# Folding an output projection into the next attention's weights, with batch turns written out

## The diff under test

The weights of the output projection are multiplied into those of the second attention's q, k and v at the start of the block (fold), its bias into theirs (fold_bias), so a half has 12 groups in place of 16. The output weight is first transposed by TensorE. The split of the next batch's first half moves from the head of a batch into the last quarter of the batch before. The loops over batches and turns in both projections and both attentions become Python loops, so that their code is written out. In the first projection the comparisons for the next count of keys begin at the end of the count before.

```diff
-    stages = (["o"] if out else []) + ["q", "k", "v"]
+    stages = ["q", "k", "v"]
...
+                for c in range(KT):
+                    if c >= 2:
+                        pe.wait_ge(wo_lo_done, c - 1)
+                    for k in range(KT):
+                        last = pe.transpose(turned[c % 2][:, k * P:(k + 1) * P], w_in[0][:, k, c * P:(c + 1) * P],
+                                            ident[:, :])
+                    last.then_inc(wo_turned, 1)
+
+                def fold_bias(n, name):
...
+                        for k in range(KT):
+                            last = pe.matmul(shift_row[:, :], shift[:, k, :], raw[:, k, :],
+                                             start=(k == 0), stop=(k == KT - 1))
...
+                        for j in range(KT):
+                            for k in range(KT):
+                                last = pe.matmul(shift_cols[:, n, j:j + 1], raw[:, k, j * P:(j + 1) * P],
+                                                 cols[:, 1, k:k + 1], start=(k == 0), stop=(k == KT - 1))
...
+                def fold(n, name):
+                    pe.wait_ge(in_lo_done, n + 1)
+                    for j in range(KT):
+                        f = KT * n + j
+                        if f >= NBANK:
+                            pe.wait_ge(fold_free, f - NBANK + 1)
+                        last = None
+                        for k in range(KT):
+                            for wa, xa in ((wo_hi, in_hi[n % 2]), (wo_hi, in_lo[n % 2]), (wo_lo, in_hi[n % 2])):
+                                first = last is None
+                                last = pe.matmul(bank[f % NBANK][:, :], wa[:, k, j * P:(j + 1) * P], xa[:, k, :],
+                                                 start=first, stop=(k == KT - 1 and wa is wo_lo))
+                        last.then_inc(fold_done, 1)
+
+                pe.wait_ge(shift_ready, 1)
+                for n, name in enumerate(stages):
+                    fold_bias(n, name)
+                    if n == 0:
+                        pe.wait_ge(wo_lo_done, KT)
+                    fold(n, name)
+                pe.wait_ge(fold_free, KT * len(stages))
+                for b in range(B):
...
-                with dve.Fori(0, B) as b:
-                    split(b, 0)
+                split(0, 0)
+                for b in range(B):
                     for g, (s, name, j) in enumerate(body):
                         if g == GT // 4:
                             split(b, 1)
+                        if g == 3 * GT // 4 and b + 1 < B:
+                            split(b + 1, 0)
...
-                with pe.Fori(0, B - 1) as it:
+                for it in range(B - 1):
                     for u in steps(False):
                         step(it, u)
```

More of the change, by code:

```diff
@@ L93, in counts @@
             return []
-        n = EACH * (g % SECOND_CHUNK)
-        first, end = (n + ahead if n else 0), n + EACH + ahead
-        return [(k, j) for j in range(min(first, NSPARSE), min(end, NSPARSE))]
+        n = EACH * (g % SECOND_CHUNK) + ahead
+        return [(k, j) for j in range(min(n, NSPARSE), min(n + EACH, NSPARSE))]
     with ExitStack() as ctx:
@@ L236, in turn @@
                             sp.dma_start(x_in[half][:, :, :], source(b + 1, half)).then_inc(x_loaded[half], 16)
-                with sp.Fori(0, B - 1) as b:
+                for b in range(B - 1):
                     turn(b)
@@ L296, in _ @@
                 split(0, 0)
-                with act.Fori(0, B - 1) as b:
+                for b in range(B - 1):
                     turn(b)
@@ L375, in evict, with begin @@
                         .then_inc(bank_free, 1)
-                def keys(it, k, tile):
-                    dve.wait_ge(same_used, it * (2 * NSPARSE) + (NSPARSE + NSAME))
-                    dve.tensor_copy(key_t[:, k, :], key1[:, bass.ds(tile, 1), :]).then_inc(key_ready, 1)
+                def begin(tile):
+                    if tile >= 2:
+                        dve.wait_ge(same_used, NSPARSE * (tile - 1) + NSAME)
+                    dve.tensor_copy(key_t[:, tile % 2, :], key1[:, tile, :]).then_inc(key_ready, 1)
+                    dve.wait_ge(key_ready, tile + 1)
+                    for j in range(LEAD):
+                        compare(tile // 2, tile % 2, j)
                 def turn(b, last=False):
-                    keys(b, 1, b * 2 + 1)
-                    dve.wait_ge(key_ready, b * 2 + 2)
                     for g in range(GT):
@@ L389, in turn @@
                             split(b + 1, 0)
-                        if g == SECOND_CHUNK and not last:
-                            keys(b, 0, b * 2 + 2)
-                            dve.wait_ge(key_ready, b * 2 + 3)
                         for k, j in counts(g, LEAD, last):
                             compare(b + (1 - k), k, j)
+                        if g % SECOND_CHUNK == SECOND_CHUNK - 1 and not last:
+                            begin(2 * b + 2 + g // SECOND_CHUNK)
                         for k in range(2):
@@ L402, in turn @@
                         evict(b, g)
-                dve.tensor_copy(key_t[:, 0, :], key1[:, 0, :]).then_inc(key_ready, 1)
-                dve.wait_ge(key_ready, 1)
-                for j in range(NSPARSE):
+                begin(0)
+                for j in range(LEAD, NSPARSE):
                     compare(0, 0, j)
@@ L409, in _ @@
                 split(0, 0)
-                with dve.Fori(0, B - 1) as b:
+                begin(1)
+                for b in range(B - 1):
                     turn(b)
@@ L458, in _, with folded_projection_block @@
                 pe.wait_ge(w_lo_done, len(stages))
-                with pe.Fori(0, B - 1) as b:
+                for b in range(B - 1):
                     turn(b)
                 turn(B - 1, True)
-def projection_block(nc, io, tag, source, weights, biases, out, q_d, k_d, v_d):
-    wq_d, wk_d, wv_d = weights
-    stages = (["o"] if out else []) + ["q", "k", "v"]
+def folded_projection_block(nc, io, tag, source, weights, biases, q_d, k_d, v_d):
+    wo_d = weights[0]
+    w_d = dict(zip("qkv", weights[1:]))
+    stages = ["q", "k", "v"]
     with ExitStack() as ctx:
@@ L473, in projection_block @@
         w_in = [m.sb(f"w_in{i}", [P, KT, D]) for i in range(2)]
+        wo_hi, wo_lo = m.sb("wo_hi", [P, KT, D], F32R), m.sb("wo_lo", [P, KT, D], F32R)
+        in_hi = [m.sb(f"in_hi{i}", [P, KT, D], F32R) for i in range(2)]
+        in_lo = [m.sb(f"in_lo{i}", [P, KT, D], F32R) for i in range(2)]
+        ident = m.sb("ident", [P, P])
+        shift = m.sb("shift", [P, KT, P])
+        folded = m.sb("folded", [P, 2, KT])
+        v_row = m.sb("v_row", [P, D])
         w_hi = {n: m.sb(f"w{n}_hi", [P, KT, D], F32R) for n in stages}
@@ L479, in projection_block @@
         x_lo = [m.sb(f"x_lo{s}", [P, KT, CH], F32R) for s in range(2)]
-        c_hi = m.sb("c_hi", [P, KT, CH], F32R)
-        c_lo = m.sb("c_lo", [P, KT, CH], F32R)
         NST = 4
@@ L487, in projection_block @@
         bank = [m.ps(f"bank{i}", [P, CH]) for i in range(NBANK)]
+        turned = [m.ps(f"turned{i}", [P, D]) for i in range(2)]
+        shift_cols, shift_row = m.ps("shift_cols", [P, 2, KT]), m.ps("shift_row", [P, D])
         w_loaded = [m.sem(f"w_loaded{i}") for i in range(2)]
-        w_hi_done, w_lo_done, cols_loaded = m.sem("w_hi_done"), m.sem("w_lo_done"), m.sem("cols_loaded")
+        cols_loaded, ident_loaded = m.sem("cols_loaded"), m.sem("ident_loaded")
+        wo_turned, wo_hi_done, wo_lo_done = m.sem("wo_turned"), m.sem("wo_hi_done"), m.sem("wo_lo_done")
+        in_hi_done, in_lo_done = m.sem("in_hi_done"), m.sem("in_lo_done")
+        shift_ready, shifted, shift_taken = m.sem("shift_ready"), m.sem("shifted"), m.sem("shift_taken")
+        fold_done, fold_hi_done, fold_free = m.sem("fold_done"), m.sem("fold_hi_done"), m.sem("fold_free")
         x_loaded = [m.sem(f"x_loaded{s}") for s in range(2)]
@@ L501, in projection_block @@
         GT = len(body)
-        exported = [g for g, (_, n, _) in enumerate(body) if n != "o"]
         with_hi = [g for g, (_, n, _) in enumerate(body) if n != "v"]
-        NEX, NHI = len(exported), len(with_hi)
-        w_d = {"o": out[0] if out else None, "q": wq_d, "k": wk_d, "v": wv_d}
-        bias_col = {"o": 1, "q": 2, "k": 3}
+        NHI = len(with_hi)
+        bias_col = {"q": 0, "k": 1}
         with nc.Block() as block:
@@ L513, in _ @@
                     pool.sem_inc(sem, ONE)
-                with pool.Fori(0, B) as b:
+                for b in range(B):
                     for s in range(2):
@@ L521, in _ @@
             def _(sp):
[L522 to L526, removed]
-                        .then_inc(w_loaded[n % 2], 16)
[L528 to L531, removed]
+                sp.dma_start(ident[:, :], io["ident"]).then_inc(ident_loaded, 16)
+                for n, src in enumerate([wo_d] + [w_d[name] for name in stages]):
+                    if n == 2:
+                        sp.wait_ge(wo_turned, KT)
```

(130 more changed lines are left out.)

## What the kernel has to compute

```python
def _L0_cond_ref(x, prior_mask, prior_indices, prior_index_mask, u_prev, Wq, bq, ..., Wo, bo):
    Q, K, V = (proj(Wq, bq), proj(Wk, bk), proj(Wv, bv))          # 16 heads of 32
    ...                                                            # dense or sparse softmax attention
    out = out.transpose(0, 2, 1, 3).reshape(Bb, Ss, Dd)
    return out @ Wo.T + bo

def _L0_attn_ref(x, Wq, bq, Wk, bk, Wv, bv, Wo, bo, rel_table):
    Q = proj(Wq, bq); K = proj(Wk, bk); V = proj(Wv, bv)
    scores = (scores_content + scores_pos) / np.sqrt(d)
    ...

x = x + _L0_attn_ref(_L0_cond_ref(x, ...), ...)                    # x is (4, 1024, 512) float32
x = x + _L0_ffn_ref(_L0_cond2_ref(x, ...), ...)
```

## The kernel as it stood

| | before |
|---|---|
| median of three runs | 4216.19 us (4215.41 to 4219.17) |
| profiled execution, its own time | 4216.03 us |
| span of the profile | 4214.2 us, 105752 instructions |
| TensorE busy | 3810.7 us (90%) |
| VectorE busy | 2984.8 us (71%) |
| ScalarE busy | 2564.0 us (61%) |
| share of the DMA engines, 2000 to 2050 us (second attention) | 1.00 |

### One profiled run, no edit

The page is one execution under the profiler, slowest core; times in us unless marked ns, Lnnn a source line. Parts: engine busy times, 40 slices in busy tenths (PEclk is TensorE's granted clock), DMA queues, the critical chain, the costliest instruction groups (busy, mean ns, idle before and its releaser), DMA issues. The chain is left out here.

```text
span 4214.2 us, 105752 instructions
## 1 busy us (share of the span) xinstructions
PE 3810.7 (90%) x33868; PEld 2863.2 (68%) x33868; DVE 2984.8 (71%) x5619; ACT 2564.0 (61%) x4634; POOL 961.9 (23%) x1390
## 2 busy tenths in 40 slices
PE   8999799999999969996999999999999996885995
PEld 4666677777777747774666666666666665764784
DVE  6654798998999953223888788878888885776234
ACT  3343687887888842222777777777777774443231
POOL 2223000000000000002444444444444441000245
PEclk9999899999999989997999999999999998996998
DMA  4445654564646423435999999999999995433469
GB/s 165 169 169 182 170 157 128 147 158 120 158 129 157 121 92 129 137 116 166 322 325 330 326 306 319 328 312 311 322 326 332 327 327 176 135 128 116 154 218 337
DMA packets 383878, 900.44 MB, mean 214 GB/s; under 512 B 68850, under 2 KB 138226, under 8 KB 383218
## 3 DMA queue, kind: packets, MB, share of 16 engines
q1 hardware_dynamic: 309970, 593.37, 43.6%
q0 software_dynamic: 71648, 297.32, 22.6%
q10 hardware_dynamic: 1728, 3.15, 0.2%
HBM read 503.99 MB, written 389.60 MB: 212 GB/s over the span
## 5 line engine op out<-in xcount | busy, mean ns | idle before, releaser
L1392 DVE CUSTOM_DVE_ANT_0 ab_scores<-ab_scores,ab_added 128x1024 f32<-128x1024 f32 x512 | 629.8, 1230 | 266.7 <-PE ab_scores L1472 212.5
L862 DVE CUSTOM_DVE_ANT_0 aa_scores<-aa_scores,aa_added 128x1024 f32<-128x1024 f32 x512 | 629.1, 1229 | 108.1 <-PE aa_scores L925 103.8
L829 ACT ACTIVATE aa_prob<-aa_scores,aa_negmax 128x1024 f32<-128x1024 f32 x512 | 570.6, 1114 | 146.2 <-DVE aa_negmax L862 139.1
L1329 ACT ACTIVATE ab_prob<-ab_scores,ab_negmax 128x1024 f32<-128x1024 f32 x512 | 570.7, 1115 | 121.1 <-DVE ab_negmax L1392 113.2
L1452 PE MATMUL ab_bank<-ab_ident,ab_prob 128*128 128x128 f32 x4096 | 624.0, 275 | 11.2 <-DVE ab_u_sb L1379 2.2
L1452 PEld LDWEIGHTS ab_bank<-ab_ident,ab_prob 128*128 128x128 f32 x4096 | 502.2, 141 | 133.1 <-DVE ab_u_sb L1379 33.2
L1460 PE MATMUL ab_bank<-ab_r,ab_q 128*128 128x384 f32 (+2 forms) x1152 | 520.3, 461 | 78.9 <-DVE ab_r L1361 22.6
L936 PE MATMUL aa_bank<-aa_ident,aa_prob 128*128 128x128 f32 x4096 | 534.2, 274 | 0.8 <-DVE aa_probT L879 0.8
L936 PEld LDWEIGHTS aa_bank<-aa_ident,aa_prob 128*128 128x128 f32 x4096 | 480.7, 141 | 72.0 <-issue 1.8
L1177 POOL DMA_DIRECT2D ab_added<-position_scores x512 | 274.5, 536 | 712.5 <-DMA position_scores<-ab_u_sb 538.6
L925 PE MATMUL aa_scores<-aa_k,aa_q 128*128 128x512 f32 x1024 | 372.9, 445 | 43.1 <-DMA aa_ident<-in_ident 16.7
(11 more groups left out here) (272 smaller groups left out, 6379.8 us busy)
## 6 DMA issues: line engine op xcount, KB each, us to landing
position_scores<-ab_u_sb SPq DMA_DIRECT2D x512, 132.0 KB, 5.7
aa_added<-prior_bias SPq DMA_DIRECT2D x128, 512.0 KB, 3.7
ab_added<-position_scores POOLq DMA_DIRECT2D x128, 512.0 KB, 7.9
position_scores<-ab_u_sb SPq DMA_DIRECT2D x512, 116.0 KB, 4.6
ab_added<-position_scores POOLq DMA_DIRECT2D x128, 448.0 KB, 6.0
position_scores<-ab_u_sb SPq DMA_DIRECT2D x512, 100.0 KB, 4.1
ab_added<-position_scores POOLq DMA_DIRECT2D x128, 384.0 KB, 5.4
position_scores<-ab_u_sb SPq DMA_DIRECT2D x512, 84.0 KB, 3.6
```

Of the source, the lines that this page charges most:

```text
L829: act.activation(prob[u % NP][:, :], scores[u % 2][:, :], ACT.Exp, bias=negmax[:, u % 4:u % 4 + 1], scale=-1.0, accum_out=den[:, tt % 2, h ...
L862: dve.tensor_tensor_reduce(out=dst[:, :], in0=dst[:, :], in1=added[tt % NADD][:, :], scale=-SCALE, scalar=3e38, op0=ALU.add, op1=ALU.min, ...
L1329: act.activation(prob[u % NP][:, :], scores[u % 2][:, :], ACT.Exp, bias=negmax[:, u % 4:u % 4 + 1], scale=-1.0, accum_out=den[:, tt % 2, h ...
L1392: dve.tensor_tensor_reduce(out=dst[:, :], in0=dst[:, :], in1=added[u % NADD][:, :], scale=-SCALE, scalar=3e38, op0=ALU.add, op1=ALU.min, a ...
```

## Timing with the edit

New time over old: 0.9725, so faster.

The changed kernel takes 4101.19 us (median of 4 runs, 4096.44 to 4107.48) against 4217.51 us before, 116.3 us less: a ratio of 0.9725, 95% interval 0.9709 to 0.9742.

What follows compares the result with a forecast made beforehand. TensorE's matmuls were taken to bound the second projection: 116 us gained less 33 us for the fold, about 83 us. With 13, 6 and 4 us from the attentions and first projection, 106 us: 4110 us, range 4080 to 4140 us.

Steps and rivals of the forecast that it cites:

- the first projection: First projection: beginning the comparisons for the next count of keys earlier should give about 4 us.
- The matmuls set the pace: Second projection: TensorE sets the pace at 0.2304 us per matmul, so removing 384 output projection matmuls saves 88.5 us.
- the wait between output groups and query groups: Second projection: the wait for the evicted output result ahead of the query groups, 13.1 us in 8 places, disappears.
- The start of the stage: Ahead of the second projection's first group: the fold's 144 matmuls add 33 us, the start otherwise stays equal.
- The turn of a batch: Second projection: a turn costs about 5.3 us, three 15.9 us; early split and no jump back gain 14 us.
- The first attention: First attention: issue waits of 15.2 us in two places look like the jump back; 13 us counted as gained.
- The second attention: Second attention: 12.4 us of issue waits, but data moves nearly all the time, so only 6 us counted as gained.
- The rival, long straight code that stalls issue: Both attentions: fetching straight code stalls each head group 7.8 or 6.2 us, adding 224 us, about 4357 us; slower: chance 0.03.

## Afterwards

### Why the prediction was right, and where its terms missed

**The main cause.** The kernel is 116.3 us faster mainly because the second projection no longer runs 384 matmuls for the output projection. With the fold alone, loops kept, the kernel took 4153.23 us, 63.1 us less than before: the groups of the second projection took 104.5 us less, and the start of the stage 40.2 us more. With the written-out turns alone it took 4185.68 us, 30.7 us less. With the early split taken back out of the changed kernel (the first half of a batch again split into high and low parts at the head of its own batch) it took 17.1 us longer. The three add up to 110.9 us. The remaining 5.4 us are within the uncertainty of the medians. The traces put them in the first projection: its stretch is 403.8 to 405.5 us in the three kernels with the old order of comparisons and 397.7 to 398.7 us in the three with the new one, and writing out its loops with the old order did not shorten it (405.0 and 405.5 us). The prediction counted 4 us there; the changed kernel shows 6.3 us.

**The matmuls set the pace: right.** The prediction priced the removed matmuls at 0.2304 us each, 88.5 us, and the wait between output groups and query groups at 13.1 us. With the fold alone the stretch of the groups fell by 104.5 us, from 390.8 to 286.3 us. And with 384 matmuls put back into the changed kernel, by running every query group twice and adding nothing else, that stretch grew by 88.8 us and the kernel by 85.4 us. Had evictions or stores been the limit, a good part of the added matmuls would have run under them at no cost.

**The start of the stage: a step that missed by 5.6 us.** The prediction took 33 us for the fold's 144 matmuls and counted the start as otherwise equal: TensorE begins sooner, after one weight instead of four, and transposes, bias products and the first split were to fill about as much. The stretch from the first attention's last matmul to the first group grew from 37.5 to 76.1 us, by 38.6 us. The changed kernel's timeline of TensorE shows the parts:

```profile
1496.66 0.33 PE L1047 MATMUL aa_oT<-aa_ident,aa_rden_wide 128*128 128x128 f32 x1
1507.55 1.94 PE L678 MATMUL pb_turned<-pb_ident,pb_w_in 128*128 128x128 f32 x8 [10.55 <-DMA pb_w_in<-in_aWo]
...
1516.08 6.96 PE L693 MATMUL pb_shift_cols<-pb_cols,pb_w_in 128*128 128x1 f32 x32 [1.14 <-DMA pb_w_in<-in_bWq]
1522.89 0.77 PE L707 MATMUL pb_bank<-pb_in_hi,pb_wo_hi 128*128 128x512 f32 x1
...
1536.26 3.63 PE L693 MATMUL pb_shift_cols<-pb_cols,pb_w_in 128*128 128x1 f32 x32
...
1550.77 3.59 PE L688 MATMUL pb_shift_row<-pb_w_in,pb_shift 128*128 128x512 f32 x8
...
1564.87 0.39 PE L707 MATMUL pb_bank<-pb_in_hi,pb_wo_lo 128*128 128x512 f32 x1
1572.80 0.77 PE L732 MATMUL pb_bank<-pb_x_hi,pb_wq_hi 128*128 128x512 f32 x1 [7.54 <-DVE pb_x_lo L645]
```

10.9 us to the first transpose, 15.3 us of transposes and first bias products, 42.0 us from the fold's first matmul to its last (two more bias products, 3.6 us each, stand among them), 7.9 us until the first split is done. The start without the fold's own 33.2 us is 42.9 us, not 37.5 us. Part of it is the clock. Granted clock of the changed kernel in three stretches (columns: window, length, busy us of PE, PEld, DVE, ACT, POOL, then the clock as a share of full speed, DMA share, GB/s):

```profile
1507.00:1523.00 16.00, 10.83 (x49) 10.09 (x49) 6.06 (x7) 6.21 (x6) 0.00 (x0) 0.50 0.71 256
1523.00:1526.00 3.00, 3.00 (x8) 2.35 (x8) 1.53 (x1) 0.00 (x0) 0.00 (x0) 0.50 0.48 136
1526.00:1565.00 39.00, 39.00 (x178) 31.28 (x176) 9.90 (x12) 8.37 (x12) 0.00 (x0) 0.98 0.05 17
```

The transposes and the first bias products ran at 0.50, that is 1.2 GHz. The bias product of the query weights, 16 matmuls of the program that the trace records as 32 one column wide, took 6.96 us there; that of the key weights, as many at full clock, 3.63 us. The fold's first twelve steps, 1522.89 to 1528.05 us, took 5.2 us, where 0.2304 us each would be 2.8 us. By these rows the clock cost about 5.7 us there, an estimate, as much as the whole miss.

**The turn of a batch: counted a little low, reason half wrong.** The prediction took 5.3 us for a turn, counted 14 us of three turns as gained and put it down to the early split and to the jump back at the loop's end together. The split alone is worth 17.1 us. The jump is worth about 1 us here: writing the turns out without the fold changed the stage from 390.8 to 389.9 us, since the jump lay under the wait for the split. The count is low in part because it was read from the first turn: summed from start to start beyond 0.2304 us, the three turns before lost 5.3, 6.4 and 6.3 us, as the lower clock lasted longer at the second and third, and after the change 0.5 us each, so 16.5 us were gained.

**The first attention: right.** 15.2 us in two places, in which TensorE waited for nothing that the profile shows (issue), were read as the jump back, and 13 us counted. With only the turns written out this attention is 13.7 us shorter and the issue waits are gone. The 13.7 us are less than the 15.2 us of waits, though the clock fell behind these jumps too (0.59 and 0.50 in the 4.3 us after them); where this stage made it up was not isolated.

**The second attention: the step that missed most.** The prediction counted 6 of the 12.4 us of issue waits, because the stage "moves data nearly all the time". It is 16.6 us shorter in the changed kernel and 22.5 us shorter with the turns alone; over the four profiled kernels whose loops are all written out its stretch lies 12.7 to 22.5 us below the kernel before. The share of busy DMA engines was the wrong witness. TensorE's waits in this stage before the change, between 1990 and 3540 us, hold not one for a DMA:

```profile
PE ab_scores L1472 <- issue: 12.4, 2, 6.2
PE ab_bank L1460 <- ACT ab_probT L1305: 12.2, 36, 0.7
PE ab_bank L1460 <- DVE ab_probT L1403: 11.9, 31, 1.1
PE ab_scores L1472 <- ACT ab_prob L1329: 2.3, 1, 2.3
```

So the two jumps were its longest waits in that window, and it got them back in full. The step that failed is the discount for the busy DMA engines, and a jump cost more than its wait. TensorE waited 6.2 us at each, and its granted clock then was 0.59 from 2407.5 to 2412 us after the first, 0.50 from 2801 to 2806 us and 0.54 from 2806 to 2811 us after the second, and 1.00 behind each. With the turns alone, where both waits are gone, TensorE's busy time in the stage fell from 1483.1 to 1473.4 us for the same 14592 recorded matmuls. The 12.4 us of waits and these 9.7 us of busy time make 22.1 of the 22.5 us. That the clock after the jumps is the whole of the 9.7 us is not shown. The changed kernel has nearly the same busy time (1473.8 us) but TensorE is idle 5.5 us longer than with the turns alone; why was not isolated.

**The rival, long straight code that stalls issue: refuted.** The prediction put the kernel at about 4357 us if it held. With the turns written out the executed instructions fell from 105752 to 95452, the bytes of the two instruction queues did not grow (4.49 and 2.11 MB before, 4.49 and 1.58 MB then), and both attentions became shorter. The Trainium skill bears on this in "Runtime: NRT & Kernel Launch", section "Instruction fetch mechanics": code is fetched ahead in sequence, and a taken branch whose target is not in the engine's window waits for a fetch. The traces agree with such a wait: the jumps cost 7.8, 7.5, 6.2 and 6.2 us, and straight code none of it. That the wait is a fetch no row shows directly, but the second instruction queue moved 2.11 and 2.13 MB in the two profiled kernels with loops and 1.58 MB in the four without.

**How much of the hit is luck.** That the total came within 9 us is in part luck, as misses cancel: by the traces 113.5 us were gained where 106 us were counted. The changed kernel gained 10.6 us more than counted in the second attention, 4.6 us more in the groups of the second projection and 2.3 us more in the first projection. It lost 5.6 us more at the start of the second projection and 4.6 us in adapter and experts, which the change does not touch.

**What stays open.** Adapter and experts take 683.7 to 685.6 us in all five later kernels against 681.0 us in the one profile before, 3 to 5 us with no cause shown. The 95% intervals of the ratios reach about 0.0017 to either side, some 7 us, so terms below that rest on the traces alone, with one profile of each kernel.

### What to carry to other kernels

Two linear maps in a row with nothing between them can be multiplied once at the start. Price it by the engine that sets the pace: here 384 matmuls out and 144 in, and count the transposes, bias products and the refilled pipeline of the setup as well (76.1 us ahead of the first group, of which 33 us are the fold). Where a jump back or a late split has nothing running over it, it is paid in full, and after it a stretch at a lower clock can be paid as well; where another wait already covers it, removing it alone gives next to nothing, so look at which of the two ends last before counting either. In a stage whose data engines are busy all the time, look at what TensorE waits for before writing off a gain on TensorE.

### What the runs showed of the hardware

- A jump back in a loop cost TensorE 6.2 to 7.8 us of issue in the attentions, each of which jumps back twice. Where the loop turned under a wait of 3.5 us in the second projection, writing it out gave 0.9 us for three jumps.
- After the 6.2 us of each jump in the second attention the granted clock was 0.59 for 4.5 us and 0.50 to 0.54 for 10 us, then 1.00.
- After 3.5 us without work, with the split put back to the head of its batch, the clock fell in the first matmuls of the next batch: at one turn 512 columns started 0.43 us apart in eight steps, then 0.23 us, with a granted clock of 0.72 from 1719 to 1725 us and 1.00 behind. The Trainium skill gives 426.7 ns for 512 columns at the lower clock in "TensorE: Matmul & The Clock Gate", section "Wait — 56ns, not 53.3ns?"; the trace agrees.
- Float32 products one column wide are far from free: 16 of the program, recorded as 32, took 6.96 us at half clock and 3.63 us at full clock, 0.22 and 0.11 us a record, against 0.23 us for a matmul of 512 columns on the split parts at full clock.
